# A different row order for the score operands: q and k parts reloaded from DRAM with a repeating read in front

## The chip, the cores and the metric

The kernel runs on one core of a Trainium2 chip, as one program. The metric is the device time in microseconds of one launch. A core has five instruction streams: TensorE (PE) multiplies matrices, VectorE (DVE), ScalarE (ACT) and GpSimd (POOL) compute elementwise, and SyncE (SP) here only issues DMAs (transfers between DRAM and the on-chip memory SBUF). A DMA is carried out by up to 16 DMA engines, and its completion adds 16 to a semaphore.

## The reference, cut to what matters

The whole program is four layers, each an attention variant and a feed-forward variant, on x of shape (64, 64, 256). The change concerns the fourth attention:

```python
def _L3_xattn_ref(q, k, v, gamma):      # q: layernorm(x); k, v: ctx; all (64, 64, 256)
    N_HEAD = 8
    B, Dq, Lq = q.shape
    h = N_HEAD; dq = Dq // h            # 8 rows of 256 per head
    qh = q.reshape(B, h, dq, Lq)
    kh = k.reshape(B, h, dq, Lk)
    vh = v.reshape(B, h, dv, Lk)
    qk = jnp.einsum('bhdq,bhdl->bhql', qh, kh) / sqrt(dq)
    sm = jax.nn.softmax(qk, axis=-1)
    ret = jnp.einsum('bhql,bhdl->bhdq', sm, vh)
    return gamma * ret.reshape(B, Dv, Lq)
```

The contraction of the scores runs over 8 channels only (dq = 8), and each head has a 256 by 256 score matrix.

## The kernel before, in words

x stays in SBUF as 32 tiles of 128 rows (two batches each); one tile has 2 batches x 8 heads = 16 units, each a 256 by 256 score matrix.

To keep float32 accuracy with bfloat16 matmuls, each of q and k is split into three bfloat16 parts (high, mid, low), so that their sum is the float32 value. All nine products of a part of q with a part of k are summed by the matmul itself: the contraction has 9 x 8 = 72 rows (R in the code, `9 * DQ3`). Row by row, the 72 rows of `q_3` and the 72 rows of `k_3` must pair every part of q with every part of k for every channel c. Two more rows (R to R + 2) subtract the row maxima in the second, turned product.

The parts travel through DRAM. In the first stage of the program (`stage_l0_attention`, line 257) GpSimd splits ctx, and SP stores the three parts of k to the DRAM tensor `k_parts` (L307). In the fourth attention (`stage_l3_attention`, line 2014) ACT and GpSimd split the normalized x, and `store` (L2109) writes the three parts of q to `q_parts`, 64 KB each. `load` (L2112 to L2125) then reads, for a tile of 128 rows:

- q (L2117): 72 rows of 8 KB, 576 KB. The source `q_parts` is viewed as 24 rows (part a, channel c), and each is read three times: row 3 * (8 a + c) + m of `q_3` is part a, channel c.
- k (L2120, three DMAs): 24 rows of 8 KB each, 192 KB. The source is the 24 rows (channel c, part m) of `k_parts`, and the whole of it is put to rows 0 to 23, 24 to 47 and 48 to 71 of `k_3`.
- vt (L2124): the values, 128 KB.

SP's program for tile t (`tile`, L2133) is: `lay_rows(t + 1)` (L2131, 16 KB, the two maxima rows of the next tile), `store(t + 4)`, a wait until the last turned product of tile t is done (L2139), because `q_3` and `k_3` have four buffers, and then `load(t + 4)`, which first waits for the landing of its stores (L2113). TensorE scores two tiles ahead (LEAD = 2): its first product of tile t is the score of tile t + 2 (L2259), which waits for all four DMAs of that tile's q and k. The turned product (L2279), the exponent on ACT (L2363), the sums on GpSimd (L2191) and the readout (L2296, L2302) are those of tile t itself. The maxima are taken by DVE (L2397). In the code `load` and `store` are also called for tiles 0 to 3 ahead of the loop (L2145 to L2154), and `lay_rows(0)` comes after `load(3)`.

Of the kernel before, what the change touches and what calls it, by code (L numbers as in the profile page):

```python
# [11 lines left out]
BF16 = mybir.dt.bfloat16  # L12
# [5 lines left out]
B, S, D = 64, 64, 256  # L18
# [19 lines left out]
H3 = 8  # L38
DQ3 = S // H3
# [14 lines left out]
def freed(t):  # L54

    return t + 1
# [17 lines left out]
def settle(eng, passed):  # L74


    eng.sem_inc(passed, 1)
# [62 lines left out]
def open_sems(nc, ctx, names):  # L140
    OPENED.append(names)
    got = {n: nc.alloc_semaphore(f"{n}_{len(OPENED)}") for n in names.split()}
    HELD.extend(got.values())
    return got
# [112 lines left out]
def stage_l0_attention(nc, c):  # L257


    with ExitStack() as ctx:  # L260
# [10 lines left out]
        s = open_sems(nc, ctx, "a_weights a_masks a_pe_pre a_gram a_wk a_mask_chain a_mask_ready a_prob_zero "  # L271
                      "xn_ready feat_ready feat_copied v_ready v_copied keys_ready key_copied rot_ready "
                      "keys_done scores_ready soft_ready prob_ready probT_ready probT_copied read_ready x_done a_chain "
                      "k_low_ready k_chain pool_passed sp_passed "
                      + " ".join([f"ctx_loaded{j}" for j in range(WIDE)] + [f"k_stored{j}" for j in range(WIDE)]))
# [11 lines left out]
        @block.sync  # L287
        def _(sp):
            for dst, src in ((wh[:, :, :], c.d["wh"].rearrange("h d e -> d h e")),
                             (whT[:, :, :], c.d["whT"].rearrange("h e d -> e h d")),  # L290
                             (wkvcT[:, :], c.d["wkvcT"]), (wkr[:, :], c.d["wkr"]),
                             (wk[:, :, 0:KVC], c.d["wkvc"].rearrange("(k p) n -> p k n", p=P))):
                sp.dma_start(dst, src).then_inc(s["a_weights"], 16)
            for b in range(2):
                src = c.d["mask"].rearrange("(t b) k -> b t k", b=2)[b:b + 1].broadcast_to([64, NT, S // 4])
                sp.dma_start(mask8[64 * b:64 * b + 64, :, :].bitcast(I32), src).then_inc(s["a_masks"], 16)
            with sp.Fori(0, NT // WIDE) as i:
                for j in range(WIDE):
                    t = i * WIDE + j
                    sp.wait_ge(s["x_done"], freed(t))  # L300
                    sp.dma_start(ctx_in[:, j, :], ctx_d[bass.ds(t * P, P), :]).then_inc(s[f"ctx_loaded{j}"], 16)
                for j in range(WIDE):
                    t = i * WIDE + j
                    sp.wait_ge(s["k_low_ready"], t + 1)
                    settle(sp, s["sp_passed"])
                    for a in range(3):
                        sp.dma_start(c.k_parts[:, a, bass.ds(t * 2 * H3, 2 * H3), :].rearrange("c h l -> h c l"),  # L307
                                     k_parts[:, j, a, :]).then_inc(s[f"k_stored{j}"], 16)
            for j in range(WIDE):
                sp.wait_ge(s[f"k_stored{j}"], 48 * (NT // WIDE) + 48)  # L310
# [1703 lines left out]
def stage_l3_attention(nc, c):  # L2014

    with ExitStack() as ctx:
        sb = lambda n, sh, dt=F32: ctx.enter_context(nc.sbuf_tensor(n, sh, dt))
        R = 9 * DQ3
# [3 lines left out]
        q = sb("q_3", [R + 2, 2 * BUF, H3 * D], BF16); k = sb("k_3", [R + 2, 2 * BUF, H3 * D], BF16)  # L2022
# [9 lines left out]
        qk_loaded = [f"qk_loaded{n}" for n in range(BUF)]  # L2032
# [3 lines left out]
        s = open_sems(nc, ctx, "pe_passed pool_passed sp_passed act_passed dve_passed key_ones_set pool_ones_set val_zeroed ones_zeroed ones_set used_ready "  # L2036
                      "gamma_loaded scaled xq_ready high_ready rest_ready mid_ready low_ready "
                      + unit_sems + " " + tile_sems + " " + " ".join(qk_loaded + rows_loaded + vt_loaded + stored))
# [20 lines left out]
        def wait(eng, sem, count):  # L2059

            if not (isinstance(count, int) and count <= 0):
                eng.wait_ge(s[sem], count)
# [38 lines left out]
        @block.sync  # L2101
        def _(sp):
            def store(a):
                wait(sp, "mid_ready", a.t + 1)
                settle(sp, s["sp_passed"])
                wait(sp, "low_ready", a.t + 1)
                settle(sp, s["sp_passed"])
                for n in range(3):
                    sp.dma_start(c.q_parts[n, :, bass.ds(a.t * 2 * H3, 2 * H3), :].rearrange("c h l -> h c l"),  # L2109
                                 parts[:, a.n % 2, n, :]).then_inc(s[stored[a.n % 2]], 16)  # L2110

            def load(a):  # L2112
                sp.wait_ge(s[stored[a.n % 2]], 48 * (uses(a) + 1))  # L2113
                settle(sp, s["sp_passed"])
                cols, both = bass.ds(2 * a.t * H3, 2 * H3), slice(2 * a.n, 2 * a.n + 2)
                q_rows = c.q_parts[:, :, cols, :].rearrange("a c h l -> (a c) (h l)").unsqueeze(1)
                sp.dma_start(q[0:R, both, :], q_rows.broadcast_to([3 * DQ3, 3, 2 * H3 * D])).then_inc(s[qk_loaded[a.n]], 16)  # L2117
                k_rows = c.k_parts[:, :, cols, :].rearrange("c m h l -> (c m) (h l)")
                for m in range(3):
                    sp.dma_start(k[3 * DQ3 * m:3 * DQ3 * (m + 1), both, :], k_rows).then_inc(s[qk_loaded[a.n]], 16)  # L2120
                if a.exists(-BUF):
                    sp.wait_ge(s["val_ready"], tile_ready(a.t) - BUF)
                    settle(sp, s["sp_passed"])
                sp.dma_start(vt[:, a.n, :, :], c.d["ctx_cols"][bass.ds(a.t, 1)].rearrange(  # L2124
                    "a p k n -> p (a k) n")).then_inc(s[vt_loaded[a.n]], 16)  # L2125

            def lay_rows(a):

                sp.wait_ge(s["rows_ready"], tile_ready(a.t))
                settle(sp, s["sp_passed"])  # L2130
                sp.dma_start(q[R:R + 2, 2 * a.n:2 * a.n + 2, :], rows[:, a.n, :]).then_inc(s[rows_loaded[a.n]], 16)  # L2131

            def tile(a):  # L2133
                if a.exists(1):
                    lay_rows(a.to(1))
                if a.exists(AHEAD):
                    store(a.to(AHEAD))
                if a.exists(BUF):
                    sp.wait_ge(s["turned_ready"], unit_ready(a.t, 3, 3))  # L2139
                    settle(sp, s["sp_passed"])  # L2140
                    load(a.to(BUF))

            sp.dma_start(gam[:, :], c.d["gamma3"].broadcast_to([P, 1])).then_inc(s["gamma_loaded"], 16)
            sp.wait_ge(s["key_ones_set"], 1)
            store(At(0, 0))  # L2145
            store(At(0, 1))
            load(At(0, 0))
            store(At(0, 2))
            load(At(0, 1))
            store(At(0, 3))  # L2150
            sp.wait_ge(s["pool_ones_set"], 1)
            load(At(0, 2))
            load(At(0, 3))
            lay_rows(At(0, 0))  # L2154
            run(sp, tile)
# [626 lines left out]
def build_program(nc, d):  # L2782
    c = Core()
    HELD.clear()
    OPENED.clear()
    c.d = d
    with ExitStack() as ctx:
        sb = lambda n, sh, dt=F32: ctx.enter_context(nc.sbuf_tensor(n, sh, dt))
        c.bank = [ctx.enter_context(nc.psum_tensor(f"bank{k}", [P, 512], F32)) for k in range(8)]
        c.x = sb("x_all", [P, NT, D])  # L2790
        c.bn = sb("bn_all", [P, NT, 6])
        c.mean = sb("mean_all", [P, NT])
        c.rstd = sb("rstd_all", [P, NT])
        c.small = sb("small", [P, 5, NT])
        c.minus_half = sb("minus_half", [P, NT])
        c.const = sb("const_sb", [P, CONST_W])
        part = lambda n: c.const[:, CONSTS[n][0]:CONSTS[n][1]]
        c.ident, c.cos, c.sin, c.before, c.iota = (part(n) for n in ("ident", "cos", "sin", "before", "iota"))
        c.moe = nc.dram_tensor("moe_rows", (NX, D), F32, kind="Internal").ap()
        c.think_rows = nc.dram_tensor("think_rows", (B, D), F32, kind="Internal").ap()  # L2800
        c.xn_rows = nc.dram_tensor("xn_rows", (NX, D), F32, kind="Internal").ap()
        c.q_parts = nc.dram_tensor("q_parts", (3, DQ3, B * H3, D), BF16, kind="Internal").ap()
        c.k_parts = nc.dram_tensor("k_parts", (DQ3, 3, B * H3, D), BF16, kind="Internal").ap()
        c.decay, c.lower = part("decay"), part("lower")
        c.cos_one = part("one")
        stage_first(nc, c)
        layers(nc, c)
        stage_last(nc, c)
# [58 lines left out]
```

## Time and profile before

| | |
|---|---|
| time, median of 3 runs | 3429.5 us (3428.97 to 3437.53) |
| profiled execution, its own time | 3428.97 us |
| its span, first to last instruction | 3427.2 us |
| mean granted TensorE clock | 0.832 of full speed |
| PE busy | 2506.4 us, 73% |
| DVE busy | 1886.1 us, 55% |
| POOL busy | 949.1 us, 28% |
| ACT busy | 1062.9 us, 31% |
| DMA queue of SP (q1) | 110576 packets, 115.24 MB, 12.5% of 16 engines |

The span and the run's time differ by 1.8 us. A time of one engine is the sum over the whole program; the stages run one after the other, so what a change in the fourth attention is worth is read from its stretch alone. That attention begins with the DMA issues at about 2233 us and ends at about 2747 us of the span. In the timeline "us" is the time of a merged group from its first start to its last end; a bracket behind a row is the idle time before it and what ended it.

### The profile page before, as it was taken

Reading aid. Unit: us, or ns where it says so; the run is one execution under the profiler, and the core shown is the slowest. Engines: PE = TensorE matmul, PEld = TensorE weight load, DVE = VectorE, ACT = ScalarE, POOL = GpSimd, SP = SyncE. Lnnn points to the kernel's source line nnn. Section 1 sums busy time; section 2 is a strip of 40 time slices with the busy share of each in tenths; the row PEclk is TensorE's granted clock in tenths of the full one; section 3 lists DMA queues with packets and bytes.
Section 4 is the critical chain, followed back from the end, with each engine's and each line's share of the span. In section 5 each row is a group of like instructions: output and inputs, shape, how many; then the busy total and the mean of one; then the engine's idle time right before and its main releaser. Section 6 shows DMA issues by size and latency. Waiting matters only on the chain. (4 is left out here: it accounts for less than half of the span.)

```text
span 3427.2 us, 60811 instructions
## 1 busy us (share of the span) xinstructions
PE 2506.4 (73%) x18444; PEld 1899.8 (55%) x18444; DVE 1886.1 (55%) x4226; ACT 1062.9 (31%) x2699; POOL 949.1 (28%) x1254
## 2 busy tenths in 40 slices
PE   4768475527544337777777589879999959999998
PEld 3657363416433226666666456535666557777775
DVE  5543691142623637777777644477888644344343
ACT  2443110002002213333333222236666612222222
POOL 2420003410100104444444222257888700000000
PEclk8879755558766658998899789979999959999999
DMA  3220003420010010000000000044444210000001
GB/s 96 57 98 31 13 0 94 95 59 6 0 37 27 25 58 1 0 0 0 0 0 0 26 0 0 0 106 95 104 106 106 56 57 0 0 0 0 0 0 49
DMA packets 114227, 120.25 MB, mean 35 GB/s; under 512 B 18848, under 2 KB 106512, under 8 KB 109424
## 3 DMA queue, kind: packets, MB, share of 16 engines
q1 hardware_dynamic: 110576, 115.24, 12.5%
q0 software_dynamic: 3584, 4.20, 0.8%
q8 instruction: 32, 0.52, 0.1%
q14 instruction: 35, 0.29, 0.0%
HBM read 91.35 MB, written 27.46 MB: 35 GB/s over the span
## 5 line engine op out<-in xcount | busy, mean ns | idle before, releaser
L2628 PE MATMUL bank<-w,xT 128*128 128x352 f32 x1152 | 387.8, 465 | 0.5 <-ACT xT L2666 0.5
L2397 DVE TENSOR_REDUCE mx<-bank 128x2 f32<-128x512 f32 x512 | 322.1, 680 | 97.5 <-PE bank L2259 95.5
L2363 ACT ACTIVATE e<-bank 128x512 f32<-128x512 f32 x512 | 269.8, 607 | 141.3 <-PE bank L2279 141.2
L2191 POOL TENSOR_TENSOR es<-e 128x256 f32<-128x256 f32 x384 | 270.0, 726 | 97.1 <-ACT e L2363 95.2
L2710 DVE TENSOR_TENSOR sig<-bank,sig 128x176 f32<-128x176 f32 x288 | 98.4, 342 | 330.0 <-ACT sig L2672 330.0
L2628 PEld LDWEIGHTS bank<-w,xT 128*128 128x128 f32 x1152 | 208.0, 192 | 85.4 <-issue 12.0
L2259 PE MATMUL bank<-k,q 72*128 72x256 bf16 x1024 | 205.8, 286 | 35.6 <-DMA k<-k_parts 34.1
L1552 POOL TENSOR_TENSOR q_l<-q_l,rot_l 64x1024 f32<-64x1024 f32 x64 | 150.5, 2351 | 249.1 <-DVE rot_l L1696 249.1
L2672 ACT ACTIVATE sig<-bank 128x176 f32<-128x176 f32 x288 | 91.3, 317 | 409.5 <-PE bank L2628 409.5
L2648 PE MATMUL bank<-w,hT 128*128 128x256 f32 (+1 forms) x832 | 206.8, 383 | 0.2 <-ACT hT L2679 0.2
L2279 PE MATMUL bank<-q,k 74*128 74x256 bf16 x1024 | 197.9, 277 | 7.8 <-DMA q<-rows 4.6
L1571 PE MATMUL bank<-qcT,wq_abs 96*128 96x128 f32 x1024 | 173.8, 349 | 11.2 <-ACT qcT L1621 11.2
L1571 PEld LDWEIGHTS bank<-qcT,wq_abs 96*128 96x128 f32 x1024 | 167.7, 261 | 19.4 <-ACT qcT L1621 19.4
L2648 PEld LDWEIGHTS bank<-w,hT 128*128 128x128 f32 (+1 forms) x832 | 153.2, 190 | 44.2 <-issue 10.6
L1593 PE MATMUL bank<-wvo,rd_l 128*128 128x256 f32 x512 | 119.1, 386 | 37.2 <-ACT rd_l L1651 37.2
L2259 PEld LDWEIGHTS bank<-k,q 72*128 72x128 bf16 x1024 | 90.8, 100 | 97.9 <-issue 55.9
L2296 PE MATMUL bank<-e,val 128*32 128x256 f32 x2048 | 140.5, 393 | 4.4 <-ACT nd L2358 3.6
L1694 DVE TENSOR_TENSOR q_l<-bank,const_sb 64x512 f32<-64x512 f32 x128 | 88.9, 694 | 91.5 <-PE bank L1571 89.7
L2711 DVE SCALAR_TENSOR_TENSOR hid<-bank,comb,sig 128x176 f32<-128x176 f32 x288 | 115.4, 401 | 36.6
L1593 PEld LDWEIGHTS bank<-wvo,rd_l 128*128 128x128 f32 x512 | 94.9, 190 | 61.7 <-ACT rd_l L1651 50.4
L1606 PE MATMUL bank<-key_l,q_l 128*64 128x64 f32 x2048 | 75.1, 227 | 63.3 <-POOL q_l L1552 37.6
L2279 PEld LDWEIGHTS bank<-q,k 74*128 74x128 bf16 x1024 | 97.6, 98 | 33.6 <-DMA q<-rows 7.1
(407 smaller groups left out, 5300.9 us busy)
## 6 DMA issues: line engine op xcount, KB each, us to landing
q<-q_parts SPq DMA_DIRECT2D x32, 576.0 KB
k<-k_parts SPq DMA_DIRECT2D x96, 192.0 KB
w<-in_e0w SPq DMA_DIRECT2D x64, 128.0 KB, 2.5
k_parts<-k_parts_a SPq DMA_DIRECT2D x96, 64.0 KB, 2.0
q_parts<-parts SPq DMA_DIRECT2D x96, 64.0 KB, 2.0
x_all<-in_x SPq DMA_DIRECT2D x4, 1024.0 KB, 9.4
ctx_in<-in_ctx SPq DMA_DIRECT2D x32, 128.0 KB
moe_rows<-zero_b SPq DMA_DIRECT2D x8, 512.0 KB, 6.6
```

The costliest lines, as they stand in the source:

```text
L1552: nc.gpsimd.tensor_tensor(q[64:P, j, hs, :], q[64:P, j, hs, :], rot[64:P, j, hs, :], ALU.add).then_inc(s["rope_added"], 1)
L1571: last = nc.tensor.matmul(bank(j, h // 4)[:, (h % 4) * P:(h % 4 + 1) * P], wq[:, h, :], qcT[:, j, :], start=True, stop=True)
L1593: last = nc.tensor.matmul(bank(j, 2)[:, 0:D], rd[:, j, hp, :], wvo[:, hp, :], start=(hp == 0), stop=(hp == HP - 1))
L2191: nc.gpsimd.tensor_tensor(es[:, n, :], e[:, n, 0, :], e[:, n, 1, :], ALU.add).then_inc(s["sum_ready"], 1)
L2259: last = nc.tensor.matmul(scores(r)[:, qt * D:(qt + 1) * D], q[0:R, b, h * D + qt * P:h * D + qt * P + P], k[0:R, b, h * D:(h + 1) * D], s ...
L2279: last = nc.tensor.matmul(scoresT(r)[:, lt * D:(lt + 1) * D], k[:, b, h * D + lt * P:h * D + lt * P + P], q[:, b, h * D:(h + 1) * D], star ...
L2296: nc.tensor.matmul(readout[32 * r:32 * r + 32, 0:D], val[:, a.n % 2, r, i, lt, :], e[:, slot(i, r), lt, :], start=(i == 0 and lt == 0), st ...
L2363: nc.scalar.activation(e[:, slot(i, r), :, :].rearrange("p k n -> p (k n)"), scoresT(r)[:, :], ACT.Exp).then_inc(s["exp_ready"], 1)
L2397: v.tensor_reduce(mx[:, a.n, 0, at:at + 2], scores(r)[:, :].rearrange("p (a n) -> p a n", a=2), AX.X, ALU.max, negate=True).then_inc(s["ma ...
L2628: op = nc.tensor.matmul(gates(e)[:, 0:2 * HID3], xT[:, j, k * P:(k + 1) * P], w13[:, k, e * 2 * HID3:(e + 1) * 2 * HID3], start=(k == 0), ...
L2648: op = nc.tensor.matmul(out((j + dt) % 2), hT[0:w, ck, :], w2[0:w, ck, :], start=(ck == 0), stop=(ck == CH - 1))
L2711: v.scalar_tensor_tensor(out=hid[:, j, e * HID3:(e + 1) * HID3], in0=gates(e)[:, HID3:2 * HID3], scalar=c.comb[:, bass.ds(t * U + e, 1)], ...
```

## The change

The DRAM tensor `k_parts` is laid out like `q_parts`, with the part outermost: (3, 8, 512, 256) instead of (8, 3, 512, 256). The rows of `q_3` are now three whole copies of the 24 rows (a, c) one after the other, instead of each row three times in a row. The rows of `k_3` are accordingly part m, repeated three times, in rows 24 m to 24 m + 23. The pairing of parts and channels is complete in both. Sizes, waits, buffers, the number of DMAs and the order of all instructions on all engines are the same. What differs is how each source is walked, as (step, count) pairs in elements of 2 bytes:

| load | source before | source after | destination, both |
|---|---|---|---|
| q (L2117) | 24 rows, 3 times each, 4096 | 3 times, 24 rows, 4096 | 72 partitions, 4096 |
| k (L2120) | 24 rows, 4096 | 3 times, 8 rows, 4096 | 24 partitions, 4096 |

```diff
-                        sp.dma_start(c.k_parts[:, a, bass.ds(t * 2 * H3, 2 * H3), :].rearrange("c h l -> h c l"),
+                        sp.dma_start(c.k_parts[a, :, bass.ds(t * 2 * H3, 2 * H3), :].rearrange("c h l -> h c l"),
                                      k_parts[:, j, a, :]).then_inc(s[f"k_stored{j}"], 16)
...
-                q_rows = c.q_parts[:, :, cols, :].rearrange("a c h l -> (a c) (h l)").unsqueeze(1)
-                sp.dma_start(q[0:R, both, :], q_rows.broadcast_to([3 * DQ3, 3, 2 * H3 * D])).then_inc(s[qk_loaded[a.n]], 16)
-                k_rows = c.k_parts[:, :, cols, :].rearrange("c m h l -> (c m) (h l)")
+                q_rows = c.q_parts[:, :, cols, :].rearrange("a c h l -> (a c) (h l)").unsqueeze(0)
+                sp.dma_start(q[0:R, both, :], q_rows.broadcast_to([3, 3 * DQ3, 2 * H3 * D])).then_inc(s[qk_loaded[a.n]], 16)
                 for m in range(3):
-                    sp.dma_start(k[3 * DQ3 * m:3 * DQ3 * (m + 1), both, :], k_rows).then_inc(s[qk_loaded[a.n]], 16)
+                    k_rows = c.k_parts[m, :, cols, :].rearrange("c h l -> c (h l)").unsqueeze(0)
+                    sp.dma_start(k[3 * DQ3 * m:3 * DQ3 * (m + 1), both, :],
+                                 k_rows.broadcast_to([3, DQ3, 2 * H3 * D])).then_inc(s[qk_loaded[a.n]], 16)
...
-        c.q_parts = nc.dram_tensor("q_parts", (3, DQ3, B * H3, D), BF16, kind="Internal").ap()
-        c.k_parts = nc.dram_tensor("k_parts", (DQ3, 3, B * H3, D), BF16, kind="Internal").ap()
+        c.q_parts, c.k_parts = (nc.dram_tensor(n, (3, DQ3, B * H3, D), BF16, kind="Internal").ap()
+                                for n in ("q_parts", "k_parts"))
```

## Rows read from the trace of the kernel before

**Rows 1.** Windows: the whole fourth attention, and one steady tile of it.

```profile
core 0: us, PE busy (x) PEld busy (x) DVE busy (x) ACT busy (x) POOL busy (x), PEclk, DMA share, GB/s
2230.00:2750.00 520.00, 471.19 (x5408) 290.73 (x5408) 397.81 (x620) 316.81 (x670) 384.46 (x647) 0.93 0.40 95
2470.30:2484.50 14.20, 14.04 (x173) 8.97 (x169) 12.15 (x20) 9.91 (x22) 11.86 (x21) 1.00 0.45 107
```

**Rows 2.** Timeline of SP, DMA issues from one tile to the next.

```profile
2471.25 2.11 SPq L2109 DMA_DIRECT2D q_parts<-parts  x3
2474.93 0.96 SPq L2117 DMA_DIRECT2D q<-q_parts  x1
2476.01 1.27 SPq L2120 DMA_DIRECT2D k<-k_parts  x3
2477.54 0.36 SPq L2124 DMA_DIRECT2D vt<-in_ctx_cols  x1
2478.44 0.61 SPq L2131 DMA_DIRECT2D q<-rows  x1
```

**Rows 3.** Timeline of PE, the first score of two successive tiles.

```profile
2470.31 0.39 PE L2259 MATMUL bank<-k,q 72*128 72x256 bf16 x2
2484.76 0.39 PE L2259 MATMUL bank<-k,q 72*128 72x256 bf16 x2 [0.23 <-DMA k<-k_parts]
```

**Rows 4.** DMA view of 2460 to 2472.2: one tile's q, k, vt and rows.

```profile
DMA packets 402, 1.33 MB, mean 109 GB/s; under 512 B 130, under 2 KB 258, under 8 KB 258
q1 hardware_dynamic: 402, 1.33, 47.5%
```

**Rows 5.** DMA view of 2472 to 2475: the three stores of one tile.

```profile
DMA packets 432, 0.20 MB, mean 66 GB/s; under 512 B 48, under 2 KB 432, under 8 KB 432
q1 hardware_dynamic: 432, 0.20, 23.8%
```

**Rows 6.** Windows: the first load of x, then three microseconds of q and k.

```profile
9.00:10.00 1.00, 0.00 (x0) 0.00 (x0) 0.69 (x3) 0.00 (x0) 0.00 (x0) 1.00 1.11 350
2463.00:2464.00 1.00, 1.00 (x16) 0.51 (x9) 0.34 (x1) 0.57 (x3) 1.00 (x2) 1.00 0.79 270
2464.00:2465.00 1.00, 1.00 (x11) 0.88 (x10) 0.86 (x2) 0.79 (x3) 1.00 (x4) 1.00 0.83 194
2467.00:2468.00 1.00, 1.00 (x13) 0.89 (x10) 1.00 (x3) 0.26 (x1) 1.00 (x3) 1.00 0.70 156
```

**Rows 7.** DMA view of 2478.0 to 2478.3, 2492.1 to 2492.4 and 2465.5 to 2468.

```profile
q1 hardware_dynamic: 12, 0.10, 82.4%
q1 hardware_dynamic: 11, 0.09, 72.5%
q1 hardware_dynamic: 75, 0.41, 77.7%
```

**Rows 8.** DMA view of 8 to 12, the load of x in 1 KB rows.

```profile
q1 hardware_dynamic: 1393, 1.39, 110.2%
```

**Rows 9.** Timeline of PE, a tile that began after a longer wait, and the next.

```profile
2363.24 0.39 PE L2259 MATMUL bank<-k,q 72*128 72x256 bf16 x2 [1.93 <-DMA k<-k_parts]
2380.66 0.39 PE L2259 MATMUL bank<-k,q 72*128 72x256 bf16 x2
```

**Rows 10.** Windows right behind that wait.

```profile
2364.00:2366.00 2.00, 2.00 (x12) 1.45 (x10) 1.78 (x4) 1.51 (x3) 1.06 (x2) 0.51 0.25 68
2368.00:2370.00 2.00, 2.00 (x20) 0.59 (x12) 0.00 (x0) 0.00 (x0) 0.19 (x1) 0.50 0.64 188
2370.00:2372.00 2.00, 2.00 (x19) 1.61 (x16) 1.34 (x3) 0.86 (x3) 0.11 (x1) 0.78 0.80 197
```

**Rows 11.** Timeline, SP and PE, the start of the attention.

```profile
2237.34 0.99 SPq L2117 DMA_DIRECT2D q<-q_parts  x1
2259.22 21.26 SPq L2131 DMA_DIRECT2D q<-rows  x2
2270.00 0.61 PE L2279 MATMUL bank<-q,k 74*128 74x256 bf16 x2 [2.06 <-DMA q<-rows]
2289.18 0.91 SPq L2117 DMA_DIRECT2D q<-q_parts  x1
```

**Rows 12.** Timeline, SP and DVE, the last q load and the attention's last instruction.

```profile
2691.54 0.96 SPq L2117 DMA_DIRECT2D q<-q_parts  x1
2746.90 0.43 DVE L2412 BATCH_NORM_STATS2 bn_all<-x_all 128x6 f32<-128x256 f32 x1 [1.47 <-POOL x_all L2214]
```

## The prediction, written before the run

> **What bounds the kernel now.** I read the windows first: the fourth attention is 520 us of the span, and in a steady tile PE is busy 14.04 of 14.20 us at clock 1.00, so PE bounds it [rows 1]. The DMA engines look idle beside it: a mean share of 0.45. That mean hides a loop. The timelines of SP and PE show it [rows 2, 3]. A tile ends at about 2470.3 and its end lets SP store the next q parts (2471.25). Their landing lets SP issue the load at 2474.93, 4.6 us after the tile's end. The load's data are there when PE starts the first score at 2484.76, after 0.23 us of waiting for it: 9.83 us after the issue. Load t + 4 is released by the end of tile t and needed when tile t + 2 begins, so two tiles must cover one tile's compute C, the 4.6 us and the latency D of the load:
>
> T = (C + 4.6 + D) / 2, or T = C where that is larger.
>
> With C = 14.0 and D = 9.8 this is 14.2 us, the tile measured. The load already lands on the last possible microsecond; anything that lengthens it lengthens every tile.
>
> **How many DMA engines carry a load.** The DMA view counts packets, and each engine that takes part in a DMA adds one tiny completion packet. For one tile's loads there are 402 packets, 144 of them 8 KB rows (402 less 258), and 130 under 512 B [rows 4]. Of the 130, 64 are the 256 B pieces of the 16 KB rows DMA; 66 completions are left for six DMAs. The three stores have 48, which is 16 each [rows 5]. If vt (128 rows) has 16 too and the rows DMA (2 destination rows) has 2, the four q and k loads have 48, so 12 each. The windows agree: the load of x keeps 1.11 of 16 engines busy, the q and k loads 0.70 to 0.83, about 12 of 16 [rows 6]. So the engines are not always 16: it is a number up to 16 that divides the outermost count. For q that count is 24 in the source and 72 in the destination, for k 24 and 24; 12 is the largest such number for all of them.
>
> **The change part by part.** No instruction is added, removed or moved, and no byte. Only the outermost count of the source changes: 3 for q, and 3 for each k load. A split of a source into equal pieces along a count of 3 gives 3 pieces. So I expect 3 engines instead of 12, each with 24 rows of q and 3 x 8 rows of k: 48 packets of 8 KB an engine and tile, where it was 12.
>
> The Trainium skill states this outright, in "DMA: Bandwidth & Descriptors", section "Rules for kernel authors": a leading zero-stride broadcast of c copies confines the DMA to at most c engines; and its section on the semaphore increment says that the count must divide the slowest dimension of both sides. The packet counts agree for 12, 16 and 2. By that rule alone the sum is the one below; by destination alone it would be the first rival.
>
> Cost of a packet: the row with the least crowding has 12 packets in 82.4% of 16 engines over 0.3 us, 3.96/12 = 0.33 us each; another 3.48/11 = 0.316 us. In the k phase 50 of 75 packets are rows (25 completions cost next to nothing): 77.7% x 16 x 2.5 us / 50 = 0.62 us [rows 7]. Three engines instead of 12 write to places 24 (q) or 8 (k) partitions apart, which should crowd less, and 350 GB/s over 16 engines [rows 6] shows that DRAM can give far more than three ask for. I take 0.33, near the fast end, and keep 0.316 and 0.62 as ends.
>
> The Trainium skill, "SBUF — State Buffer", section on the DMA port swizzle, has partitions in groups of four share a port, so that k's 24 rows reach six ports. Twelve engines on six ports would take twice the time each, which is the 0.62 against 0.316 [rows 7]; three engines at those distances would not meet.
>
> Latency of the load: now, the whole q, k, vt and rows traffic is 47.5% x 16 x 12.2 = 92.7 engine-us [rows 4]. vt is 128 packets at 110.2% x 16 x 4 / 1393 = 0.051 us [rows 8], 6.5 us; the small ones about 2. That leaves 84.2 us for 144 rows, 0.585 each, 7.0 us for 12 in a row on one engine. D = 9.83, so 2.8 us are fixed (issue, first packet, completion). After: D = 2.8 + 48 x 0.33 = 18.6 us.
>
> Compute of a tile: TensorE will stand still between tiles, and then runs slower. A tile that began after only 1.93 us of waiting took from 2363.24 to 2380.66, 17.4 us instead of 14.2 [rows 9]; the granted clock behind the wait was 0.51 and 0.50 (the 1.2 GHz level) and rose again in the stretch at 2370 [rows 10]. In the new kernel every tile begins so. I add 0.6 us, because the rows DMA of the next tile now queues behind the load on the same low-numbered engines: C = 18.0.
>
> T = (18.0 + 4.6 + 18.6) / 2 = 20.6 us.
>
> The second limit gives the same. The stores of the next load queue behind the present one: after its last row, a DMA engine still has vt (8 x 0.051 = 0.4), rows (32 pieces at the stores' 23.8% x 16 x 3 / 432 = 0.026, 0.85) and stores (27 x 0.026 = 0.7) [rows 5, 8], then about 1 us to the landing and its wait, 3.0 in all. From the issue to the last row it is D less about 1 us of completion, 17.6. T = 20.6.
>
> Start: load 0 is issued at 2237.34 [rows 11] and its first row moves some 1.7 us later. Loads 0 to 3 follow each other on the same engines: 4 x (15.8 + 0.4 + 0.7) = 67.6, so load 3 is in at 2306.6. The maxima rows of tile 0 are issued after load 3 and land about 1.5 us behind it; tile 0 can't turn before 2308 (2270.00 before [rows 11]). It ends at 2308 + 17.4 = 2325.4, and load 4 is issued at 2330 (2289.18 before). With 27 more periods the last load is issued at 2330 + 27 x 20.6 = 2886.2, against 2691.54: +194.7 us. From there to the end it was 55.4 us [rows 12]; it grows by the longer latency (8.8) and about 3 us of slow clock. Sum: +206 us, on the profiled 3428.97 us as on the median 3429.5 us (they differ by 0.5 us): 3636 us.
>
> The stores of k in the first stage change their step alone, 16 destination rows in both; the waits list none for them. I cost them at nothing, bounded by 1 us either way; the cover is POOL and ACT work of that stage.
>
> **Rivals.**
>
> (a) The split goes by the destination alone. 72 and 24 also give 12, and no DMA of this trace tells the two readings apart. Then 12 engines carry the same bytes in another order. It could only win back waits for k in the steady part (the 1.93 and 0.23 us of rows 3 and 9 are its kind) or lose as much: 3425 to 3433 us, not slower. The point from which it decides is a completion count of 12 a load. Against it: 12 engines would have to cut a source whose outer count is 3. 7%.
>
> (b) Three engines, but packets stay as slow as now, since three engines read the same DRAM row at the same time. At the measured mean of 0.585: D = 30.9, last row at 29.9, T = 3.0 + 29.9 = 32.9 (the second limit); start 4 x 29.2 = 117, load 4 issued at about 2380; 27 x 32.9 = 888; last issue 3268, +577, with the tail about +600: 4030 us. In the middle, 0.42 a packet: T = 3.0 + 1.8 + 20.2 = 25.0, last issue 2347 + 675 = 3022, about +345: 3775 us. 13% for 0.40 and more together.
>
> (c) The clock costs more or less than one tile shows. All of it slow, C about 24: T = (24 + 4.6 + 18.6)/2 = 23.6, +81 more: 3717 us. None of it slow and packets at 0.309: T = 19.4, 3600 us. This is inside my case's range.
>
> (d) It is faster by another way, as by shorter issues on SP: SP is idle most of a tile [rows 2], so nothing hangs on it. 1%.
>
> **How the numbers follow.** Three engines at 0.31 to 0.40 us a packet: 79%, 3590 to 3730 us, likeliest 3636. Rival (b) 13%, (a) 7%, (d) 1%. The range for 8 in 10 is 3585 to 3780: it reaches into (b), whose side is the longer one. A measurement of this kernel tells 0.3%, about 10 us, from no change. Slower by more: 79 + 13 = 92%. Within: 6% from (a). Faster by more: 2%.
>
> **What would show it.** In the new profile, the DMA view of one tile's loads has 30 completions instead of 66 (12 + 16 + 2), 94 packets under 512 B; windows during a load show a DMA share near 0.19 (3 of 16) and 70 to 80 GB/s; q issues lie 20 to 21 us apart; PE waits for k about 3 to 6 us a tile and the clock is near 0.5 behind each wait. All stages before 2233 us and behind the attention take what they took. If the share stays near 0.75, (a) holds and my number is wrong by 200 us; if a packet takes over 0.4 us, the mechanism is right and its size is not.

## The result and the profile after

| | before | after |
|---|---|---|
| time, median (lowest to highest) | 3433.5 us (3429.0 to 3439.4) | 3621.8 us (3618.4 to 3629.5) |
| ratio, 95% interval | | 1.0551 (1.0524 to 1.0578) |
| profiled execution, own time | 3428.97 us | 3623.61 us |
| its span | 3427.2 us | 3621.8 us |
| fourth attention, start to end | 2223.2 to 2747.6 | 2227.0 to 2942.0 |
| mean TensorE clock granted, whole span | 0.832 | 0.811 |

The change costs 188 us by the medians and 194.6 us by the two spans. The fourth attention grew by 190.6 us. It starts 3.8 us later, and what lies behind it takes 679.6 us in one profile and 679.8 us in the other. The 3.8 us arose in stages that the change does not touch.

The page of after, first its lines on the whole span, then the line of the first scores of the attention (busy time, mean ns of one, idle time ahead of them and what ended it):

```profile
PE 2573.6 (71%) x18426; PEld 1923.9 (53%) x18444; DVE 1889.0 (52%) x4226; ACT 1069.2 (30%) x2699; POOL 948.7 (26%) x1254
q1 hardware_dynamic: 109424, 115.24, 9.9%
L2260 PE MATMUL bank<-k,q 72*128 72x256 bf16 x1024 | 224.5, 308 | 131.8 <-DMA k<-k_parts 131.8
```

Two things stand here at once. PE is busy 67 us longer for the same matmuls (the 18 fewer that are counted are missing records, all ahead of this attention), which is a lower clock and not more work. And q1 moves the same 115.24 MB in 1152 fewer packets (110576 before), which is 36 for each of the 32 tiles: four loads of 9 completion packets less.

Windows of after (columns as in [rows 1]): the whole attention; two microseconds into a tile that began with a wait for k; the middle of that tile; the wait behind it:

```profile
2227.00:2942.00 715.00, 542.95 (x5408) 314.40 (x5408) 403.23 (x628) 323.95 (x673) 385.56 (x648) 0.80 0.19 69
2488.00:2490.00 2.00, 2.00 (x14) 1.18 (x15) 1.84 (x4) 1.32 (x4) 1.63 (x4) 0.50 0.03 6
2498.00:2500.00 2.00, 2.00 (x28) 1.38 (x29) 2.00 (x3) 1.98 (x5) 1.95 (x5) 1.00 0.20 82
2504.00:2506.00 2.00, 0.00 (x0) 0.00 (x0) 0.20 (x1) 0.18 (x1) 0.54 (x1) 1.00 0.20 82
```

In [rows 6] the q and k loads kept 0.70 to 0.83 of the 16 DMA engines busy. Here the share is 0.20, little over 3 of 16, at 82 GB/s. In the last window it is still 0.20 while PE does nothing: PE waits for a transfer that uses a fifth of the DMA engines.

The loop of one tile in the timelines of SP and PE after, against [rows 2, 3]:

```profile
2484.93 2.17 SPq L2109 DMA_DIRECT2D q_parts<-parts  x3
2488.68 0.85 SPq L2117 DMA_DIRECT2D q<-q_parts  x1
2489.64 2.40 SPq L2120 DMA_DIRECT2D k<-k_parts  x3
2504.82 2.15 SPq L2109 DMA_DIRECT2D q_parts<-parts  x3
2508.52 0.83 SPq L2117 DMA_DIRECT2D q<-q_parts  x1
```

```profile
2485.91 0.39 PE L2260 MATMUL bank<-k,q 72*128 72x256 bf16 x2 [1.85 <-DMA k<-k_parts]
2506.82 0.39 PE L2260 MATMUL bank<-k,q 72*128 72x256 bf16 x2 [2.87 <-DMA k<-k_parts]
```

The load is issued at 2488.68 and PE starts on its data at 2506.82: D = 18.1 us, where it was 9.83. The tile before took from 2485.91 to 2503.95 (2506.82 less the 2.87 us of waiting): C = 18.0. From there to the next q issue at 2508.52 it is 4.6 us, as before.

Not every tile is like this one. Over the loads 6 to 30, D stays within 17.8 to 18.9 us, but the wait ahead of the first score runs from 1.2 to 5.4 us (mean 2.9), and the tile behind it takes 16.1 to 18.4 us (mean 17.5). From the middle of the attention on, two kinds of tile alternate:

```profile
2584.51 2.15 SPq L2109 DMA_DIRECT2D q_parts<-parts  x3
2589.94 0.83 SPq L2117 DMA_DIRECT2D q<-q_parts  x1
```

```profile
2588.52 0.61 PE L2260 MATMUL bank<-k,q 72*128 72x256 bf16 x2 [4.88 <-DMA k<-k_parts]
2607.91 0.39 PE L2260 MATMUL bank<-k,q 72*128 72x256 bf16 x2 [1.49 <-DMA k<-k_parts]
```

Here the load comes 5.4 us behind its stores, and 3.75 us in the loop above. The load before it was issued at 2570.09 and its last row ended at 2587.9, so these stores, which go over all 16 engines [rows 5], were through only behind it, and the next load was issued 2.0 us after that row. The two kinds give periods of about 19.6 and 21.2 us (20.35 is the mean of all 27): one is set by the end of a tile, the other by the transfers alone.

### The profile page after: what moved, and what is told of

Its sections match the earlier page's. It is cut to its first block and busy times, and to the rows that moved or that the text cites. A ratio compares the mean times of both kernels' runs of the same rounds, so it can differ in the third digit from the quotient of the medians.

```text
span 3621.8 us, 60793 instructions
## 1 busy us (share of the span) xinstructions
PE 2573.6 (71%) x18426; PEld 1923.9 (53%) x18444; DVE 1889.0 (52%) x4226; ACT 1069.2 (30%) x2699; POOL 948.7 (26%) x1254
## 3 DMA queue, kind: packets, MB, share of 16 engines
q1 hardware_dynamic: 109424, 115.24, 9.9%
## 5 line engine op out<-in xcount | busy, mean ns | idle before, releaser
L2260 PE MATMUL bank<-k,q 72*128 72x256 bf16 x1024 | 224.5, 308 | 131.8 <-DMA k<-k_parts 131.8
L2280 PE MATMUL bank<-q,k 74*128 74x256 bf16 x1024 | 217.0, 299 | 30.6 <-DMA q<-rows 28.0
L2297 PE MATMUL bank<-e,val 128*32 128x256 f32 x2048 | 162.1, 441 | 4.2 <-ACT nd L2359 3.4
```

What stands on the lines that cost most here:

```text
L2260: last = nc.tensor.matmul(scores(r)[:, qt * D:(qt + 1) * D], q[0:R, b, h * D + qt * P:h * D + qt * P + P], k[0:R, b, h * D:(h + 1) * D], s ...
L2280: last = nc.tensor.matmul(scoresT(r)[:, lt * D:(lt + 1) * D], k[:, b, h * D + lt * P:h * D + lt * P + P], q[:, b, h * D:(h + 1) * D], star ...
L2297: nc.tensor.matmul(readout[32 * r:32 * r + 32, 0:D], val[:, a.n % 2, r, i, lt, :], e[:, slot(i, r), lt, :], start=(i == 0 and lt == 0), st ...
```

## The experiments

Each ran beside the kernel before on one chip; a ratio is against that. "Period" is the mean distance of the 27 q issues from load 4 to load 31 (before 14.90 us, after 20.35). "Last row" is the end of a load's last 8 KB row behind its first issue. That, the length of one row's transfer and the first row's delay were counted packet by packet in the trace. It is the median over the loads. Other figures are rows of a view, or medians of the runs.

| kernel | median, us | before beside it | ratio (95%) | period | last row |
|---|---|---|---|---|---|
| 12 engines each, after's k order | 3415.7 | 3428.1 | 0.996 (0.995 to 0.997) | 14.16 | 8.1 |
| 8 engines each | 3443.4 | 3428.1 | 1.005 (1.003 to 1.006) | 15.35 | 9.6 |
| 3 engines each | 3622.5 | 3428.1 | 1.058 (1.055 to 1.060) | 20.35 | 17.7 |
| after, its DMAs cut up | 3467.0 | 3428.1 | 1.012 (1.009 to 1.015) | 15.75 | 10.2 |
| q's edit alone | 3551.0 | 3425.4 | 1.038 (1.035 to 1.040) | 18.47 | 14.1 |
| k's edit alone | 3530.6 | 3425.4 | 1.031 (1.029 to 1.034) | 17.77 | 12.8 |
| after, k issued first | 3596.2 | 3425.4 | 1.050 (1.047 to 1.053) | 19.51 | |
| before, k issued first | 3404.1 | 3425.4 | 0.994 (0.992 to 0.996) | 14.03 | 7.7 |
| before, q in two halves | 3429.0 | 3427.0 | 1.000 (1.000 to 1.001) | 14.82 | |
| before, both of these | 3405.3 | 3427.0 | 0.994 (0.993 to 0.996) | 14.02 | |
| q's edit, k issued first | 3504.1 | 3427.0 | 1.023 (1.020 to 1.025) | 16.86 | |
| q's edit, a third of k | 3512.1 | 3429.4 | 1.025 (1.023 to 1.027) | 17.01 | 11.5 |

### Is it the number of DMA engines? 12, 8 and 3 with one form of DMA

Theory: a load is carried by the largest number of engines up to 16 that divides the outermost count of both sides. Rival: it is the order, with each DRAM row read several times in a row or by three engines at once. All three kernels load q and k alike, as three DMAs of 24 rows each, and TensorE waits for six DMAs instead of four. (The q and k channels then meet in other pairs than in the reference; shapes and bytes are the same.) The first, against before, cut to the loads:

```diff
-q_rows = c.q_parts[:, :, cols, :].rearrange("a c h l -> (a c) (h l)").unsqueeze(1)
-sp.dma_start(q[0:R, both, :], q_rows.broadcast_to([3 * DQ3, 3, 2 * H3 * D])).then_inc(s[qk_loaded[a.n]], 16)
-k_rows = c.k_parts[:, :, cols, :].rearrange("c m h l -> (c m) (h l)")
+q_rows = c.q_parts[:, :, cols, :].rearrange("a c h l -> (a c) (h l)")
+for m in range(3):
+    sp.dma_start(q[3 * DQ3 * m:3 * DQ3 * (m + 1), both, :], q_rows).then_inc(s[qk_loaded[a.n]], 16)
+k_rows = c.k_parts[:, :, cols, :].rearrange("m c h l -> (m c) (h l)")
```

In the second the tensors are (8, 4, rows), in the third (3, 9, rows), one entry unused, so that the two outer dimensions don't merge and 8 or 3 stays outermost:

```diff
+q_rows = c.q_parts[:, 0:3, cols, :].rearrange("c a h l -> c a (h l)")     # second
+q_rows = c.q_parts[:, 0:DQ3, cols, :].rearrange("a c h l -> a c (h l)")   # third
```

12 engines:

> Base of a series. q is read by three DMAs of 24 rows and k by three DMAs of 24 rows, in the order (part, channel) for both, so the pairing of the parts is not kept and only the time is read. Both sources are one run of 24 rows: 12 DMA engines each. Theory (the number of DMA engines sets the load's latency D, and a tile is (C + 4.6 + D) / 2): as the kernel before, with 0.3 us more of issuing a tile, 3425 to 3450 us, 6 x 12 = 72 completions of q and k a tile. Rival (the new order of the rows in DRAM and SBUF costs, not the number of engines): k's layout and order are those of the changed kernel here, so part of the loss would show, 3500 us or more.

8 engines:

> Same six DMAs, but the DRAM tensors are padded to (8, 4, ...) and read as 8 x 3 rows, which do not merge into one run: 8 engines each. Pairing not kept. Theory: 18 rows an engine and tile. At the uncrowded 0.33 us a row D = 2.8 + 5.9 = 8.7, at the present mean of 0.585 D = 13.3; since 24 neighbouring partitions crowd 12 engines more than 8, I expect the middle, 0.45: D = 10.9, tile 15 us, 3435 to 3480 us. If a row keeps 0.585 us: tile 16.5, about 3490 us. Rival (order of rows): as e1.

3 engines:

> Same six DMAs, tensors padded to (3, 9, ...) and read as 3 x 8 rows: 3 engines, each reading rows of its own, where the changed kernel has its three engines read the same row at the same time. Pairing not kept. Theory: only the count matters, tile 20.4 us as in the changed kernel plus up to 0.3 for the issues: 3615 to 3640 us, 8 KB packets of 0.31 to 0.33 us. Rival (three engines on one DRAM row slow each other): packets clearly shorter than the 0.33 of the changed kernel and 10 to 20 us less. Rival (order of rows alone): this differs from e1 only in a pad, so it would take as long as e1, about 3440 us.

The DMA view of one whole period counts the packets of one tile. "Under 512 B" holds 64 pieces of the 16 KB rows DMA, 16 completions of vt, 2 of the rows DMA, 48 of the stores, 130 in all; what is above 130 are completions of q and k. In this order: before, after, 12, 8 and 3 engines:

```profile
DMA packets 834, 1.52 MB, mean 104 GB/s; under 512 B 178, under 2 KB 690, under 8 KB 690
```

```profile
DMA packets 798, 1.52 MB, mean 77 GB/s; under 512 B 142, under 2 KB 654, under 8 KB 654
```

```profile
DMA packets 858, 1.52 MB, mean 109 GB/s; under 512 B 202, under 2 KB 714, under 8 KB 714
```

```profile
DMA packets 834, 1.52 MB, mean 109 GB/s; under 512 B 178, under 2 KB 690, under 8 KB 690
```

```profile
DMA packets 804, 1.52 MB, mean 73 GB/s; under 512 B 148, under 2 KB 660, under 8 KB 660
```

Above 130 stand 48 = 4 x 12, 12 = 4 x 3, 72 = 6 x 12, 48 = 6 x 8 and 18 = 6 x 3. The count is the divisor in every form, also where the count of the destination (24) would have allowed 12. The kernel with 3 engines, which repeats no DRAM row within a DMA and gives each engine rows of its own, costs 194 us (3622.5 us, after 3621.8), and its rows take as long as those of after (mean 0.332 us, median 0.312). So the number of engines is enough to explain the loss, and three engines on the same DRAM row cost nothing that can be measured. The 8 engine kernel lost 15 us, as expected, at 0.43 us a row.

The 12 engine kernel missed what I expected: it is 12 us faster than before, with the same number of engines. The timeline of SP shows its issues:

```profile
2467.79 1.14 SPq L2118 DMA_DIRECT2D q<-q_parts  x3
2469.02 1.14 SPq L2121 DMA_DIRECT2D k<-k_parts  x3
```

Three q DMAs are issued in 1.14 us, where the single one of before took 0.96 [rows 2], and their first row moves 0.91 us behind the issue (before 1.73). A row takes as long in both (mean 0.56 us); the last one comes 0.8 us earlier, just as the first does.

### Undo it with after's row order kept

```diff
-q_rows = c.q_parts[:, :, cols, :].rearrange("a c h l -> (a c) (h l)").unsqueeze(0)
-sp.dma_start(q[0:R, both, :], q_rows.broadcast_to([3, 3 * DQ3, 2 * H3 * D])).then_inc(...)
+q_rows = c.q_parts[:, :, cols, :].rearrange("a c h l -> (a c) (h l)")
+for m in range(3):
+    sp.dma_start(q[3 * DQ3 * m:3 * DQ3 * (m + 1), both, :], q_rows).then_inc(...)
+for m in range(3):      # k: nine DMAs of 8 rows, each to the 8 partitions it had in after
+    for r in range(3):
+        sp.dma_start(k[DQ3 * (3 * m + r):DQ3 * (3 * m + r + 1), both, :], k_rows).then_inc(...)
```

> The changed kernel with its row order and its layout of k_parts kept, output the same, but the repeats written as DMAs of their own: q as three DMAs of 24 rows (12 engines), k as nine DMAs of 8 rows (8 engines). Theory: the loss goes nearly all; 12 issues instead of 4 take about 3 us more on SP, D about 11, tile about 14.9: 3440 to 3470 us. Rival (the row order or the same DRAM row read three times is the cause): still 3600 us.

Every row goes to the partition that it has in after, and is read from the same place. Only the repeat is now in separate DMAs, so that 24 and 8 are outermost. The kernel is 39 us above the before beside it, where the kernel with 3 engines each is 194 us above the same before: 80% of the loss is gone. One period has 238 packets under 512 B, 108 completions of q and k, which is 3 x 12 + 9 x 8:

```profile
DMA packets 894, 1.52 MB, mean 80 GB/s; under 512 B 238, under 2 KB 750, under 8 KB 750
```

The order of the rows is not what costs. The 39 us that are left go with eight engines for k and twelve issues instead of four, as expected; the two were not told apart.

### Each half of the edit alone

```diff
 # q's edit alone: unsqueeze(0) and broadcast_to([3, 24, ...]) for q; k and k_parts as before
 # k's edit alone: k_parts (3, 8, ...), stored and loaded as in after; q as before
```

> The kernel before with the new reading of q alone (the three copies in front), k as before; the pairing of the parts is not kept. Theory: q on 3 engines (24 rows each at 0.33), k on 12; engines 0 to 2 carry 24 + 6 rows, 9.9 us, D = 12.7. With a compute time of 14.2 (clock kept) to 17.4 (clock fallen) a tile the period is 15.8 to 17.4 us: 3465 to 3505 us. Rival (only the engines' load counts, nothing of the loop): 9.9 us of transfer stay hidden under 14 us of compute, 3430 us.

> The kernel before with k's new layout and reading alone, q as before; pairing not kept. Theory: q on 12 engines (6 rows at 0.5), k on 3 (24 rows at 0.33), 10.9 us, D = 13.7, period 16.3 to 17.9: 3480 to 3520 us, more than e5 by 10 to 20 us. Both losses together are less than that of the changed kernel (about 190 us), because one tile less behind the edge costs nothing: e5 + e6 give 90 to 150 us. Rival: as e5, 3430 us.

Both missed. q's edit costs 125 us and k's 105 us, where I had expected less from each and less from q than from k. Together that is 230 us, more than the 188 us of both. Two terms of the expectations failed.

First, the rows. Windows of q's edit alone, load issued at 2569.25: the fourth to sixth microsecond behind it, then the eighth to twelfth:

```profile
2573.00:2575.00 2.00, 2.00 (x33) 1.22 (x30) 2.00 (x3) 2.00 (x5) 1.91 (x5) 1.00 0.79 175
2577.00:2581.00 4.00, 1.62 (x26) 0.68 (x24) 1.86 (x4) 1.45 (x4) 1.92 (x3) 1.00 0.22 87
```

While k's 12 engines are at work (share 0.79, PE without a wait), the median row takes 0.59 to 0.61 us; it falls to 0.312 us only when k is done, from the eighth microsecond on (share 0.22, PE soon idle). I had let q's rows cost 0.33 us beside k's. In after nothing crowds, and the row is at 0.31 us nearly throughout. Whether q's rows are themselves slow or wait behind k's on the same engines can't be read here: the trace has no record of which engine a row ran on.

Second, the clock. PE of q's edit alone, two successive waits for a load and the tile between them, and the issue of the second load:

```profile
2584.11 0.61 PE L2259 MATMUL bank<-k,q 72*128 72x256 bf16 x2 [5.49 <-DMA k<-k_parts]
2602.05 0.39 PE L2259 MATMUL bank<-k,q 72*128 72x256 bf16 x2
2621.24 0.61 PE L2259 MATMUL bank<-k,q 72*128 72x256 bf16 x2 [5.14 <-DMA k<-k_parts]
```

```profile
2606.69 0.87 SPq L2117 DMA_DIRECT2D q<-q_parts  x1
```

Two matmuls take 0.61 us behind the wait where they take 0.39 otherwise. Only every second tile waits. Here it takes C = 17.9 us (2584.11 to 2602.05), and two periods are C + 4.6 + D = 17.9 + 4.6 + 14.6 = 37.1 us. Over the tiles that wait, C is 17.7 us on average, against 14.1 for the others; in k's edit alone it is 17.6. So the step of the clock is paid nearly in full in both single edits, and only once in after, which has them both.

### Is q's row dear because of k's traffic?

Two more kernels with q's edit alone. One issues k's loads first, before SP waits for the q parts (the same move of lines as below). The other loads only the first of k's three groups from the fifth tile on (k then holds old values in 48 of 72 partitions):

```diff
-for m in range(3):
+for m in range(1 if a.exists(-BUF) else 3):
```

> e5 (only q read by 3 engines, pairing not kept) took 125 us more where 35 to 80 were expected. In its trace the 8 KB packets take about 0.6 us while the nine other engines load k, and 0.312 us afterwards. Here k is issued first, so q's three engines run alone. Theory (they were slowed by k's engines beside them): q's packets 0.31 us nearly throughout, load complete 17.2 us after the tile's end, period 17.3 instead of 18.5: 3505 to 3525 us. Rival (the 0.6 us are q's own, from the start of every load): period stays near 18, 3540 us or more.

> e5 once more, with two of k's three DMAs left out after the fourth tile (the rows of the first four loads stay), so that two thirds of k's traffic are gone; the pairing isn't kept either. Open from e5: are q's three engines slow (0.417 us a row on average, last row 14.1 us behind the issue) because nine other engines move k beside them for 4 us, or because q's rows themselves start slowly? Engines 0 to 2 now carry 26 rows instead of 30. Theory (k's traffic beside them): about 0.33 to 0.35 us a row, last row 10.4 to 11 us behind the issue, period 15.5 to 16.9: 3470 to 3495 us. Rival (q's own speed, 0.417 stays): last row at 12.4 us, period 17.7, 3520 to 3535 us. e11 could not tell this, since issuing k first also takes latency out of the loop whatever the rows cost.

The first came out at 3504.1 us, just under the range of the theory, and settles nothing: k's data were still moving for the first 4 us of q's load, and rows took 0.6 us there too. The second missed both numbers, 3512.1 us between the theory's 3470 to 3495 and the rival's 3520 to 3535, but its trace tells more. One load of it, issued at 2586.47: DMA view of 2590.5 to 2595.5, window of 2590 to 2595:

```profile
q1 hardware_dynamic: 51, 0.38, 19.0%
2590.00:2595.00 5.00, 5.00 (x63) 3.30 (x64) 5.00 (x8) 4.06 (x9) 4.76 (x9) 1.00 0.19 73
```

46 of the 51 are rows: 19.0% x 16 x 5 / 46 = 0.33 us each. The last row ends 11.5 us behind the issue instead of 14.1, with two thirds of k gone and q as it was. The three engines carry 26 rows instead of 30. With 1.6 us to the first row and 0.33 us a row the last one would end at 10.2 and 11.5 us, so q's extra falls from 2.6 to 1.3 us. k's traffic is thus the cause of at least half of it, and the row is slow only while k moves. That the third of k that is left makes up the rest fits, but was not tested. The time failed by the clock again: I had let C fall with the wait, but PE still waits about 3 us at every second tile and runs that tile in 17.2 us. (17.2 + 4.6 + 12.4) / 2 = 17.1, measured 17.01.

### The order of issue, and the length of a DMA

```diff
 def load(a):
+    for m in range(3):
+        sp.dma_start(k[3 * DQ3 * m:3 * DQ3 * (m + 1), both, :], k_rows).then_inc(s[qk_loaded[a.n]], 16)
     sp.wait_ge(s[stored[a.n % 2]], 48 * (uses(a) + 1))
     ...
     sp.dma_start(q[0:R, both, :], q_rows.broadcast_to([3 * DQ3, 3, 2 * H3 * D])).then_inc(s[qk_loaded[a.n]], 16)
-    for m in range(3):
-        sp.dma_start(k[3 * DQ3 * m:3 * DQ3 * (m + 1), both, :], k_rows).then_inc(s[qk_loaded[a.n]], 16)
```

k of a tile was stored long before; only q has to wait for its stores. The same move in after and in before:

> The changed kernel, but SP issues k's three DMAs before it waits for the landing of q's stores, since k does not depend on them. Output the same. Theory (latency in the loop): k's 24 rows an engine move while the stores land; the load is complete about 21.5 us after the tile's end instead of 23.2, period about 19.5 instead of 20.4: 3590 to 3605 us, 20 to 30 us less. Rival (the three engines' throughput alone bounds, 17.8 us a tile): nothing to gain beyond it, period 17.9 to 18.5 and 3550 us, or no change at all if they were always busy.

> The kernel before with the same edit: k's DMAs ahead of the wait for q's stores. Output the same. Theory: D is shorter by about 1.8 us, the loop gets slack, and the waits for k with their slow clock behind them go; the mean period falls from 14.9 to 14.1 to 14.3 us over 27 tiles: 3405 to 3420 us, 10 to 25 us faster than before. Rival (TensorE bounds anyway): within 5 us of before.

In after it gives 26 us by the medians, as expected; they come from different rounds, and the 27 periods alone give 23 us (20.35 to 19.51). Before with this move is 3404.1 us, 21 us faster than before and the fastest kernel of this study. Its SP timeline and the window of its steady part:

```profile
2470.58 2.10 SPq L2109 DMA_DIRECT2D q_parts<-parts  x3
2472.97 1.15 SPq L2116 DMA_DIRECT2D k<-k_parts  x3
2474.30 0.97 SPq L2120 DMA_DIRECT2D q<-q_parts  x1
```

```profile
2350.00:2650.00 300.00, 297.02 (x3630) 193.71 (x3625) 259.26 (x407) 211.36 (x452) 254.98 (x431) 1.00 0.45 110
```

k's issues now stand in the time in which the stores land. PE is busy 297.0 of 300 us at clock 1.00. The same window of before:

```profile
2350.00:2650.00 300.00, 288.60 (x3428) 183.15 (x3424) 245.76 (x386) 199.29 (x426) 239.81 (x407) 0.98 0.44 103
```

There PE issues 3428 matmuls in the stretch, with k first 3630. The period of 14.90 us of before held a few tiles that waited 1.8 us or more and then ran slow, as [rows 9] has one (16.0 us a tile over the first eight periods), and a wait of up to 0.6 us at every second tile afterwards (14.4 us). With both gone it is 14.03, the tile's own compute.

Why the 12 engine kernel was faster: I held that shorter DMAs start sooner. Two halves of q, 36 rows each, on 12 engines as before:

```diff
+for n in range(2):
+    sp.dma_start(q[36 * n:36 * (n + 1), both, :], q_rows[12 * n:12 * (n + 1)].broadcast_to(
+        [12, 3, 2 * H3 * D])).then_inc(s[qk_loaded[a.n]], 16)
```

> The kernel before with q's one DMA of 72 rows cut into two of 36 rows, still 12 engines each; output the same. The base of the series (e1) came out 12 us faster than before, and there q's first packet moves about 0.8 us earlier behind its issue. Theory (a DMA starts to move data only when the whole of it is issued, so shorter DMAs start earlier): first packet 0.4 to 0.5 us earlier, period 14.9 down to 14.4: 3415 to 3424 us. Rival (e1 was faster by its order of rows, which spreads the destination partitions otherwise): no change, 3426 to 3432 us.

> Both edits on the kernel before: k ahead of the wait for q's stores (e8), and q in two DMAs (e9); output the same. Theory: e8 already reached a period of 14.03 us, which is TensorE's own 14.0, so the second edit finds nothing to win: 3398 to 3408 us, the same as e8. Rival (the loop still costs something in e8): another 5 to 10 us.

```profile
2473.02 1.95 SPq L2118 DMA_DIRECT2D q<-q_parts  x2
```

That theory fell. Each half takes 0.98 us to issue, as the whole did, its first row moves 1.6 us behind the issue, and the time is unchanged; with k first the halves change nothing either, as expected. What parts the kernels is the form. A DMA whose rows are a plain two-dimensional list (k of before; q and k of the 12 engine kernel; all of the cut-up one) is issued in 0.28 to 0.38 us and its first row moves 0.9 us behind. One with a third dimension on the source, a repeat or a gap, takes 0.7 to 0.98 us and 1.55 to 1.73 us, in every kernel where I counted it (before, after, 8 and 3 engines, the halves). The 12 engine kernel differs from before in this and in the order of its rows. Its rows are no faster, so the earlier start is what the trace shows for its 12 us; a kernel with the plain form alone was not run, and what in the form costs the time was not taken apart.

## Why the prediction was right, and where its terms were off

The prediction was 3636 us, the measurement 3621.8. Both the mechanism and the sign held.

**3 engines instead of 12: right.** 142 packets under 512 B in a period, less the 48 of the stores, are the 94 announced; the page's 1152 missing packets and the share of 0.20 say the same. Rival (a), the split by destination alone, needed 12 completions a load and has 3. Here trace and the Trainium skill agree: "DMA: Bandwidth & Descriptors", "Rules for kernel authors", lets an outermost count c below 16 confine the whole DMA to at most c engines. The runs have it for 3 and 8; an outermost count of 24 gave 12.

**0.33 us a row: right.** Mean 0.333, median 0.312; the mean is higher because the first rows of each load take about 1 us. The DMA view of after from 2494 to 2500:

```profile
DMA packets 64, 0.48 MB, mean 81 GB/s; under 512 B 5, under 2 KB 5, under 8 KB 5
q1 hardware_dynamic: 64, 0.48, 19.3%
```

19.3% x 16 x 6 / 59 rows = 0.314 us. Rival (b), rows as dear as before since three engines read one DRAM row, fell with this, and once more with the 3 engine kernel. The value of 0.33 was read from moments when little else moved [rows 7], and that is what the new kernel turned all its moments into.

**D = 18.6, C = 18.0, T = 20.6: nearly right, in part by luck.** Measured means: 18.1, 17.5 and 20.35. C came close because a tile that waited could be found in before [rows 9, 10]. Its 0.6 us for the rows DMA was right too: PE waits 0.5 us for it in a tile of after. But C is not one number. It is 17.9 to 18.4 us behind waits of 4.5 to 5.4 us and 16.1 to 16.6 behind those of 1.2 to 2.0 us in the same half; behind the one of 1.49 us shown above the granted clock is 0.98 from 2608 to 2610 and 0.50 from 2610 to 2612. In the first half waits of 1.8 us were followed by tiles of 17.8 to 18.3 us, so no threshold can be read. PE waits 2.9 us on average, where "about 3 to 6" was announced and the prediction's own T less C is 2.6.

With these means the first limit alone gives (17.5 + 4.6 + 18.1) / 2 = 20.1 us. The rest is the second limit, which the prediction named and took for equal: it holds back every second load, 2.0 to 2.3 us behind the last row where 3.0 were expected. With 17.5 us to the last row that makes 19.6 us, the short one of the two periods. C, D and this term were each set a little high.

Where the +206 us went, by the three parts of the sum:

| term | predicted | measured |
|---|---|---|
| stages ahead of the attention | 0 | +3.8 |
| load 4 issued later than 2289.18 | +40.8 | +33.7 (2326.68, less 3.8) |
| 27 periods above 14.90 | 27 x 5.70 = +153.9 | 27 x 5.45 = +147.1 |
| last q issue to the end of the last instruction (before 55.8) | +11.8 | +9.7 |
| behind the attention | 0 | +0.2 |
| sum | +206 | +194.5 |

The issue of load 4, of the last load, and the attention's last instruction:

```profile
2326.68 0.82 SPq L2117 DMA_DIRECT2D q<-q_parts  x1
2876.27 0.82 SPq L2117 DMA_DIRECT2D q<-q_parts  x1
2941.32 0.43 DVE L2413 BATCH_NORM_STATS2 bn_all<-x_all 128x6 f32<-128x256 f32 x1 [1.48 <-POOL x_all L2215]
```

Three terms were each a few us too large: 7 in the start, 7 in the periods, 2 in the tail; the 3.8 us from untouched stages hid a part of that. The rows of the start and of most of each load took 0.31 us, the end of my bracket that I had not chosen. The stages ahead are run-to-run variation: over the kernels of this study, the attention starts from 0.5 us earlier to 8.8 us later than in before's profile.

**No price for the issues, since no instruction is added: missed, though hidden.** The issue of k grew from 0.42 to 0.80 us a DMA by the timeline (1.27 and 2.40 us for three). I named no price for that. It does not reach the sum, since three engines need 16 us for rows that SP has handed over in 4. And at the start SP is held where it issues, with no wait in its program:

```profile
2242.15 2.26 SPq L2120 DMA_DIRECT2D k<-k_parts  x3
2247.94 8.50 SPq L2120 DMA_DIRECT2D k<-k_parts  x3
2262.47 9.87 SPq L2120 DMA_DIRECT2D k<-k_parts  x3
2276.99 5.92 SPq L2120 DMA_DIRECT2D k<-k_parts  x3
```

The same three DMAs take 2.26 and later 2.40 us. The long ones come while an earlier load is still unfinished on the three engines. That these had no room for more descriptors is argued from this and was not tested.

**k's stores: right.** They are issued and land as before, 2.0 us in the middle, and the stage ends at 234.1 us (234.0).

**In the experiments** my own formula was used too loosely: for q's edit alone I let k's traffic cost nothing and C stay low. With the means that the tiles behind a wait have in each trace, it gives (17.7 + 4.6 + 14.9) / 2 = 18.6 for q alone (measured 18.47), (17.6 + 4.6 + 13.4) / 2 = 17.8 for k alone (17.77) and 17.1 for the third of k (17.01). These are fits after the run, not forecasts.

## What to carry to other kernels

Look at the outermost count on both sides of each DMA, and check it in the trace by its completion packets: a broadcast or a reordering that puts a 3 outermost leaves 3 engines of 16, and neither bytes nor instructions show it. The mean DMA share hides such a load (0.40 before, 0.19 after over the attention, both far from full); compare the load's issue-to-use time with the time that its buffers leave it. And issue a load whose data are ready ahead of a wait that it does not need: here that alone made the kernel before 0.6% faster.

## What the runs showed of the hardware that I had not expected

- The start of a DMA went with its form in every kernel here: plain rows 0.28 to 0.38 us of issue and 0.9 us to the first row, with a third dimension 0.7 to 0.98 us and 1.55 to 1.73 us, whatever the length (36 and 72 rows alike).
- With three engines at work, each moves an 8 KB row from DRAM in 0.309 to 0.312 us, 26 GB/s. While k's twelve engines run beside them, the row takes 0.59 to 0.61 us. With twelve engines for all it takes 0.56 us on average (0.32 to 0.33 at single moments [rows 7]), with eight 0.43 us. What slows it was not tested.
- Three engines that read the same DRAM row at the same time are as fast as three with rows of their own (period 20.35 us in both).
- Behind waits of 1.2 to 5.4 us of PE the granted clock fell to 0.50 in after, at once or about 2 us later; the tile then took 16.1 to 18.4 us instead of 14.1.
- SP was held 5.9 to 9.9 us in issuing three DMAs that else take 2.3 to 2.4 us.
